# Splitting a sort's wide passes, moving the first step's keys within SBUF, and reordering gathers and scatters in a graph-attention kernel

### What is the reference?

```python
src = concat([edge_index[0], loops]); dst = concat([edge_index[1], loops])
e = leaky_relu(a_src[src] + a_dst[dst], 0.2)
ee = exp(e - segment_max(e, dst)[dst])
alpha = ee / (segment_sum(ee, dst)[dst] + 1e-16)
agg = segment_sum(h[src] * alpha[:, :, None], dst) + b_gat
scores = layernorm(agg).reshape(M, HEADS, NUM_EXPERTS).mean(1)   # M = 16384 nodes
topk_s, topk_i = top_k(scores, 2); w = softmax(topk_s)
out = sum over experts of g * (gelu(x @ W1 + b1) @ W2 + b2)      # g: w where chosen, else 0
```

### What was edited?

- `compare` on full 2560 columns works on at most 1024 columns at once where all go one way and 2048 where directions alternate, so that an operation has at most 512 elements per partition; 640 becomes 512 + 128, and 1280 becomes 512 + 512 + 256.
- The first step's keys go from the sorted list straight to their buffer by DMAs within SBUF, ahead of the store to DRAM and of the search; `new_sources(0, 0)` runs before the first rest passes of the second list. GpSimd's row gathers begin before `find_rows(0, 2)`.
- Both scatters of head terms move into the second half (`(j, u) == (0, 1)`), behind 20 and 36 of its gathers.
- The passes of the second list done within the search are 4, 2, 3 and 4 in place of 4, 6 and 5.

```diff
-REST_IN_WAITS = (4, 10, 15)
+REST_IN_WAITS = (4, 6, 9, 13)
...
+            def first_keys():
+
+                sk, per = sorted_keys[0].bitcast(I32), COLS[0] // (2 * T)
+                whole_, left_ = P // per, P % per
+                put(keyb[0:whole_ * per, 0, 1:], sk[0:whole_], keys_in[0])
+                put(keyb[whole_ * per:, 0, 1:], sk[whole_:whole_ + 1, 0:left_ * 2 * T], keys_in[0])
+                with nc.allow_non_contiguous_dma(reason="one key per run"):
+                    put(keyb[1:whole_ * per + 1, 0, 0:1], sk[0:whole_, 2 * T - 1::2 * T], keys_in[0])
+                    put(keyb[whole_ * per + 1:, 0, 0:1],
+                        sk[whole_:whole_ + 1, 2 * T - 1:(left_ - 1) * 2 * T:2 * T], keys_in[0])
+
             def store_keys(l):
                 sp.wait_ge(keys_final, l + 1)
+                if l == 0:
+                    sp.wait_ge(prev_zero, 1)
+                    first_keys()
...
             store_keys(0)
             sp.wait_ge(keys_stored, 32)
-            sp.wait_ge(prev_zero, 1)
-            for k in (0, 1):
-                load_keys(k, k)
+            load_keys(1, 1)
...
+            begin_half(0, 0, 0)
+            rows_of(0, 0, 10)
             find_rows(0, 2)
-            begin_half(0, 0, 0)
-            rows_of(0, 0, 12)
+            rows_of(0, 10, 18)
             find_rows(0, 3)
-            rows_of(0, 12, 28)
+            rows_of(0, 18, 30)
             pool.wait_ge(rounds_ready, 1)
             rounds = pool.value_load(span_i[0:1, 0:1], min_val=1, max_val=ROUNDS)
             windows(0, 0, rounds, 0)
-            rows_of(0, 28, 44)
+            rows_of(0, 30, 46)
             windows(0, 1, rounds, 0)
-            scatter_starts(0)
-            rows_of(0, 44, T)
-            pool.wait_ge(wide_counted, 1)
-            scatters = pool.value_load(scat_i[0:1, 0:1], min_val=2, max_val=TILES)
-            with pool.Fori(1, scatters) as t:
-                scatter_starts(t)
+            rows_of(0, 46, T)
...
             def half(k, u, j, pair, b):
-                if (j, u) != (0, 0):
+                if (j, u) == (0, 1):
+                    begin_half(k, u, b)
+                    rows_of(2 * b + u, 0, 20)
+                    scatter_starts(0)
+                    rows_of(2 * b + u, 20, 36)
+                    pool.wait_ge(wide_counted, 1)
+                    scatters = pool.value_load(scat_i[0:1, 0:1], min_val=2, max_val=TILES)
+                    with pool.Fori(1, scatters) as t:
+                        scatter_starts(t)
+                    rows_of(2 * b + u, 36, T)
+                elif (j, u) != (0, 0):
                     begin_half(k, u, b)
                     rows_of(2 * b + u)
...
                 if u == 0:
-                    dve.wait_ge(keys_in[b], 32 * (pair + 1))
+                    dve.wait_ge(keys_in[b], 32 * (pair + 1) + (32 if b == 0 else 0))
...
+                if part is None and a.shape[1] == COLS[1]:
+                    width = STAGE // 2 if dir_bit is None else STAGE
+                    for at_ in range(0, COLS[1], width):
+                        end = min(at_ + width, COLS[1])
+                        last = compare(a[:, at_:end], b[:, at_:end], cmp_bit, dir_bit)
+                    return last
...
             sort_levels(0, 0, EXCHANGES)
+            new_sources(0, 0, 0, 0)
             start_rest(0, REST_IN_WAITS[0])
...
             find_blocks(0)
-            new_sources(0, 0, 0, 0)
+            new_sources(0, 1, 0, 0)
             widest_runs()
+            start_rest(REST_IN_WAITS[0], REST_IN_WAITS[1])
             find_rank(0, 2)
-            new_sources(0, 1, 0, 0)
-            start_rest(REST_IN_WAITS[0], REST_IN_WAITS[1])
+            start_rest(REST_IN_WAITS[1], REST_IN_WAITS[2])
             find_rank(0, 3)
...
-            start_rest(REST_IN_WAITS[1], REST_IN_WAITS[2])
+            start_rest(REST_IN_WAITS[2], REST_IN_WAITS[3])
```

More of the change, by code:

```diff
@@ L647, in load_keys @@
                 with nc.allow_non_contiguous_dma(reason="one key per run"):
[L648 to L653, removed]
+                    put(keyb[:, b, 0:1], key_prev[ds(k * STEP_EDGES - 1, STEP_EDGES)].rearrange(
+                        "(p c) -> p c", c=2 * T)[:, 0:1], keys_in[b])
             store_keys(0)
             sp.wait_ge(keys_stored, 32)
-            sp.wait_ge(prev_zero, 1)
-            for k in (0, 1):
-                load_keys(k, k)
+            load_keys(1, 1)
             sp.wait_ge(rank2_ready, 2)
```

### What does the profiler show before the change?

How to read it: one execution, slowest core, us unless ns; L and a number is a source line. 1 busy time by engine, 2 the same in 40 slices (tenths; PEclk the granted TensorE clock), 3 DMA queues, 4 the chain that set the end, 5 groups by cost and what they waited for, 6 DMA issues and landing times.

```text
span 2793.6 us, 22244 instructions
## 1 busy us (share of the span) xinstructions
PE 1006.5 (36%) x4867; PEld 678.1 (24%) x4867; DVE 2192.0 (78%) x4223; ACT 779.9 (28%) x1624; POOL 1263.3 (45%) x1234
## 2 busy tenths in 40 slices
PE   6777777399711100893455523350000000000000
PEld 3554555266411100562333312230000000000000
DVE  5899898999999989999899898996644313832888
ACT  3555554244311100342333422231100000000443
POOL 0000000000000045777777777777777777736740
PEclk8777666599855555996777767675555555555555
DMA  2222323992100021231322323114212122343686
GB/s 58 66 71 76 76 70 112 377 109 78 57 0 0 0 21 24 69 84 38 54 54 57 47 38 58 27 42 61 37 20 24 21 19 15 45 44 83 193 253 216
DMA packets 257720, 195.08 MB, mean 70 GB/s; under 512 B 101592, under 2 KB 207445, under 8 KB 257239
## 3 DMA queue, kind: packets, MB, share of 16 engines
q1 hardware_dynamic: 189766, 114.21, 18.1%
q0 software_dynamic: 44544, 37.27, 8.6%
q10 hardware_dynamic: 23314, 42.60, 4.6%
HBM read 94.51 MB, written 99.73 MB: 70 GB/s over the span
## 4 chain that ended last, share of the span: by engine, by line
POOL 39%; DVE 22%; issue 15%; DVEq 11%; PE 6%; DMA 4%; ACT 2%; ACTq 0%; POOLq 0%; SPq 0%
POOL sb_rows_g L809 36%; DVE sb_xi L1714 4%; DVE sb_xi L1707 3%; PE bank L965 2%; DVE sb_inv L1414 2%; DVEq L1723 2%; DVE sb_hid_y L1549 2%; DVEq L1445 2%; DVEq L1435 2%; DVE sb_stats L1387 1%; DVE sb_xi L1762 1%; DVE sb_xi L1739 1%; DVE sb_y_new L2295 1%; POOL sb_agg L809 1%; DMA out_x<-sb_y_new 1%
## 5 line engine op out<-in xcount | busy, mean ns | idle before, releaser
L809 POOL DMA_INDIRECT sb_rows_g<-scr_node,sb_srcs x1024 | 1055.3, 1031 | 312.1 <-issue 311.8
L1714 DVE TENSOR_TENSOR sb_xi<-sb_xi 128x128 f32<-128x128 f32 (+4 forms) x744 | 374.0, 568 | 26.9 <-ACT sb_xi L1202 16.1
L1031 PE MATMUL bank<-sb_ident,sb_xi 128*128 128x128 f32 x448 | 94.9, 388 | 520.6 <-DVE sb_xi L1714 283.0
L1052 PE MATMUL bank<-sb_w,sb_hid_y 128*128 128x128 f32 x2048 | 262.6, 281 | 0.0
L1042 PE MATMUL bank<-sb_tnT_in,sb_w 128*128 128x512 f32 x512 | 232.7, 607 | 58.5 <-DVE sb_sinks L1914 33.1
L1052 PEld LDWEIGHTS bank<-sb_w,sb_hid_y 128*128 128x128 f32 x2048 | 238.2, 191 | 29.0 <-issue 29.0
L809 POOL DMA_INDIRECT sb_hid_y<-scr_level,sb_row_at x8 | 7.8, 974 | 511.3 <-DVE sb_row_at L1473 509.2
L1707 DVE TENSOR_TENSOR sb_xi<-sb_xi 128x768 f32<-128x768 f32 (+3 forms) x232 | 219.3, 945 | 14.8 <-issue 1.3
L1225 ACT ACTIVATE sb_hid_y<-bank,sb_b1c 128x512 f32<-128x512 f32 x256 | 164.4, 690 | 227.4 <-PE bank L1042 225.0
L805 POOL DMA_DIRECT2D scr_adst_at_starts<-sb_zeros x1 | 1.0, 1002 | 487.0 <-DMA sb_xi<-in_L_ffn_edge_index 487.0
L1708 DVE TENSOR_TENSOR sb_xi<-sb_xi 128x768 f32<-128x768 f32 (+3 forms) x232 | 218.4, 941 | 0.0
(11 more groups left out here) (346 smaller groups left out, 2194.6 us busy)
## 6 DMA issues: line engine op xcount, KB each, us to landing
scr_expert_out<-sb_y_new ACTq DMA_DIRECT2D x64, 512.0 KB, 3.8
sb_y_in<-scr_expert_out SPq DMA_DIRECT2D x32, 1024.0 KB, 6.7
scr_state<-sb_zeros POOLq DMA_DIRECT2D x6, 3072.0 KB, 40.3
sb_rows_g<-scr_node,sb_srcs POOLq DMA_INDIRECT x1024
scr_state<-sb_state SPq DMA_DIRECT2D x16, 768.0 KB, 6.1
scr_tnT<-sb_tnT SPq DMA_DIRECT2D x34, 256.0 KB, 2.0
sb_tnT_in<-scr_tnT ACTq DMA_DIRECT2D x34, 256.0 KB, 2.7
sb_xa<-in_x SPq DMA_DIRECT2D x64, 128.0 KB, 2.5
```

What stands on the lines that cost most here:

```text
L809: pool.indirect_dma_start(to, None, table, bass.IndirectOffsetOnAxis(ap=index, axis=0), **kw).then_inc(s, 16)
L1031: last = pe.transpose(bank[b][:, m * P:(m + 1) * P], src[:, (4 * b + m) * P:(4 * b + m + 1) * P], ident[:, :])
L1052: last = pe.matmul(po[:, e * C:(e + 1) * C], hid[u][:, 2 * e + a, r * P:(r + 1) * P], w2[:, e, a], start=FA, stop=e == EXPERTS - 1 and a == 1)
L1714: last = dve.tensor_tensor(vb[:, :, d, :, c], va[:, :, d, :, 0], va[:, :, d, :, 1], ALU.min if c == d else ALU.max)
```

### How fast was the old version?

| | before |
|---|---|
| median of 3 runs | 2792.33 us (2790.22 to 2794.08) |
| profiled execution | 2795.37 us, span 2793.6 us |
| VectorE (DVE) busy | 2192.0 us (78%) |
| GpSimd (POOL) busy | 1263.3 us (45%) |
| TensorE (PE) busy | 1006.5 us (36%) |
| ScalarE (ACT) busy | 779.9 us (28%) |
| chain that ended last, by engine | POOL 39%; DVE 22%; issue 15%; DVEq 11%; PE 6%; DMA 4% |

### What did the forecast say?

GpSimd's row gathers were taken to set the time from 990 to about 2470 us. Early start, scatter waits and gather relief summed to 61 us, taken as 56 for a likely wait: 2736 us, range 2714 to 2764.

### Faster or slower?

Change in run time: -0.41%.

The change makes the kernel a little faster: 2779.43 us (12 runs) against 2792.28 us for the kernel before (12 runs), 12.9 us less; the ratio is 0.9959, with a 95% interval of 0.9942 to 0.9976. 56 us had been forecast.

The account below looks back on a forecast made before the run.

Parts of the forecast that it names:

- The early start of the gathers: After the first list's keys are final at 990 us: keys moved within SBUF start row gathers at about 996, gaining 10 us.
- The waits ahead of the scatters: GpSimd's two data waits before head-term scatters: placed 20 and 36 gathers later, they go, gaining about 21 us.
- The relief of the gathers by shorter operations: GpSimd's gathers beside VectorE's 640 and 1280 operations: at 1.35 us each after the split, they save 14 and 18 us.
- VectorE's price: VectorE before the second list is sorted: splitting 640 and 1280 operations adds about 50 us of work.
- The slack of VectorE: Gather buffers, freed about 110 us before GpSimd takes them: 50 us more work and 60 us earlier gathers use that up.
- a wait of some microseconds: GpSimd waiting for VectorE once the 110 us gather-buffer lead is used up: called likely; sum 61 us, gain taken 56.

### Why was the prediction wrong: the gain was made on GpSimd and waited away at one store?

The forecast was 2736 us, 56 us faster; the kernel took 2779.43 us, 12.9 faster. The main cause is a wait of 57.9 us that the forecast didn't have: GpSimd, ahead of time, stops in front of the store of a mended row (terms of an earlier step that GpSimd fetches, VectorE corrects and GpSimd stores back), which VectorE makes later than before. With that store and its fetch placed one half step later, and nothing else touched, the change takes 2726.3 us, 64.2 under the kernel before.

**The early start of the gathers: right.** The forecast took 10 us from moving the keys within SBUF. From the first list's keys being final to the first indirect operation it was 17.0 us before and is 7.3 after: 9.7 us. The first row gather, which had to wait for a search, came 23.4 us after the keys and comes 9.0 us after them now.

**The waits ahead of the scatters: right.** The forecast took 21 us. They were 21.4 us and are 0.6 us of issue now. The two together brought GpSimd to the store 31.5 us earlier: 836.7 us after the keys against 868.2, with the rest of the change in place and the wide passes left whole.

**The relief of the gathers by shorter operations: right in kind and size.** The forecast was 32 us. With the split as the only change GpSimd came to the store 31.8 us earlier, and between two kernels that differ in the split alone and don't wait there it was worth 37.0 us (2763.26 against 2726.3). The timeline after shows wide passes on VectorE in pieces of 512 and 256 (start us, us, engine, line, operation):

```profile
1250.69 0.69 DVE L1727 TENSOR_TENSOR sb_xi<-sb_xi 128x512 f32<-128x512 f32 x1
1251.30 0.68 DVE L1728 TENSOR_TENSOR sb_xi<-sb_xi 128x512 f32<-128x512 f32 x1
...
1253.11 0.46 DVE L1727 TENSOR_TENSOR sb_xi<-sb_xi 128x256 f32<-128x256 f32 x1
...
1253.97 0.69 DVE L1727 TENSOR_TENSOR sb_xi<-sb_xi 128x512 f32<-128x512 f32 x1
...
1257.25 0.69 DVE L1727 TENSOR_TENSOR sb_xi<-sb_xi 128x512 f32<-128x512 f32 x1
```

and the gathers on GpSimd beside them:

```profile
1250.37 1.06 POOL L817 DMA_INDIRECT sb_rows_g<-scr_node,sb_srcs  x1 [0.30 <-issue]
...
1254.36 1.12 POOL L817 DMA_INDIRECT sb_rows_g<-scr_node,sb_srcs  x1 [0.30 <-issue]
...
1258.30 1.06 POOL L817 DMA_INDIRECT sb_rows_g<-scr_node,sb_srcs  x1 [0.30 <-issue]
1259.67 0.94 POOL L817 DMA_INDIRECT sb_rows_g<-scr_node,sb_srcs  x1 [0.30 <-issue]
```

An indirect operation takes 0.94 to 1.12 us there, and one starts every 1.33 us (1250.37 to 1259.67). Beside the pieces of 512 and 128 that operations of 640 have become, single gathers still take up to 1.26 us, but on average one starts every 1.35 us (984.50 to 995.31). Before, it was every 1.55 us beside operations of 640 elements (1.16 and 1.33 us in turn) and every 1.48 beside 1280. There the gathers kept step with VectorE, one to each operation: two of each take the same 2.96 us.

```profile
1499.57 1.49 DVE L1707 TENSOR_TENSOR sb_xi<-sb_xi 128x1280 f32<-128x1280 f32 x1
1500.62 1.26 POOL L809 DMA_INDIRECT sb_rows_g<-scr_node,sb_srcs  x1 [0.30 <-issue]
...
1502.18 1.10 POOL L809 DMA_INDIRECT sb_rows_g<-scr_node,sb_srcs  x1 [0.30 <-issue]
1502.54 1.49 DVE L1707 TENSOR_TENSOR sb_xi<-sb_xi 128x1280 f32<-128x1280 f32 x1
1503.58 1.26 POOL L809 DMA_INDIRECT sb_rows_g<-scr_node,sb_srcs  x1 [0.30 <-issue]
```

The Trainium skill, in "SBUF — State Buffer", section "SBUF: two separate sides", says that an operation of VectorE with two SBUF inputs and a GpSimd operation that reads SBUF exclude each other on a shared port pair, and that the one that comes second waits for the whole operation. Gathers that keep step with VectorE's operations of 1280 agree with it. So does one that started 0.28 us behind the first operation of such a train (at 1830.24 us, before): it took 2.02 us and ended 0.89 us after the second operation had begun. No run here isolated the port.

**VectorE's price: right in kind, too large.** The forecast gave VectorE 50 us more work. When it mended the row of step 1 it was 25.4 us late with the whole change (861.1 against 835.7) and 22.9 us with the split alone, and over the whole kernel its busy time rose by 34.5 us. Before, a pass in operations of 1280 came every 2.96 us (1829.96 to 1832.92); after, in six pieces, every 3.28 us (1253.97 to 1257.25), for a piece of 512 lasts 0.69 us but the next one starts after 0.61. So durations overstate the price; how the 50 us were added up the forecast doesn't say.

**The slack of VectorE: the step that failed.** The forecast held that VectorE frees a gather buffer about 110 us before GpSimd takes it, and named no other tie between the two; for "a wait of some microseconds" it took 5 us off its sum of 61. The buffers weren't the trouble: with the store moved away, VectorE still had the sources of every half after the first ready 22.6 us or more ahead. But there is a second and closer tie, the mended row. From step 4 on, GpSimd stores the mended row of step k - 3 behind the gathers of step k's first half, and VectorE mends it at the start of step k - 1's second half. So at step 4 the store needs VectorE to be at most two half steps behind GpSimd, where the buffers let it be three behind when the next half's gathers start, and VectorE's half steps have the sort in them there. The slack at the store was 32.4 us in the kernel before: VectorE was done at 1825.62 us of the profile, and GpSimd came at 1858.06. It never showed as a wait, so a list of waits couldn't warn of it; it is read from the code and from two times in the timeline.

With that slack the sum comes out. GpSimd gained 64.1 us up to the store. It could use only the 32.4 us of slack, less the 25.4 us by which VectorE came later: 7.0 us. Measured from store to store it was 6.5 us (862.0 against 868.5), and 2.8 us came behind it, 9.3 in this profile; the median of the runs is 12.9.

It also follows that the parts don't add. The early gathers and later scatters without the split gain 19.6 us (2770.95 against 2790.54), since GpSimd then arrives only 4.6 us ahead of the mend. The split alone gains 8.0 us (2782.51 us, within its noise), and both together 11.1 against the same runs. Once the first part has used up the slack, the split's relief is waited away and its price on VectorE counts: by the medians it costs 8.5 us (2779.43 against 2770.95). The two ratios' intervals overlap (0.9942 to 0.9976 and 0.9909 to 0.9955), though ten of the twelve runs with the split are slower than the slowest of the six without it. With the store and its fetch half a step later the split gains 37.0 us, and there the intervals lie far apart.

What stays open: with the wide passes left whole, GpSimd starts the store 26.3 us early after its wait of 5.5 us, and the end comes 22.6 us early in the profile; with the store moved as well it passes the old place 30.3 us early, and the end comes 25.0 us early. Some 4 to 5 us are lost on the way. More gathers then run beside the sort, at their slower pace, which would explain such a loss, but it wasn't isolated.

### What carries over to other kernels?

Before a gain on one engine is counted, list every wait in its instruction list, those that cost nothing today too, and read from the timeline how long each releaser had been done: the smallest of these slacks, less whatever the change adds to the releaser, bounds what a gain ahead of it is worth. Here a wait that cost 0 us before took 57.9 of the 64.1 us gained ahead of it. And a small store or fetch that nobody needs soon shouldn't stand in the middle of an in-order queue of gathers: moving one such pair by half a step was worth 53.1 us (2779.43 to 2726.3).

### What did the runs show of the hardware?

- A GpSimd gather of 128 rows took 0.94 us at its shortest, and the next one started 0.30 us behind it. Beside VectorE operations with two SBUF inputs one started every 1.33 us at pieces of 512 and 256, every 1.55 at 640 and every 1.48 at 1280. Shorter pieces on VectorE were worth 37.0 us to a kernel bound by such gathers.
- Short operations of VectorE overlap: 512 elements last 0.69 us but start 0.60 us apart, 640 elements last 0.82 us and came 48 in 36.65 us, 0.76 apart. The price of splitting is therefore less than durations say: 0.32 us for a pass of two operations of 1280 made into six. The Trainium skill, in "VectorE: DVE Perf Modes", section "The TRN2 errata — SBUF-src ops pay a fixed extra latency per instruction", has (N + 151)/0.96 ns for an fp32 `tensor_tensor` add of N elements, 691 ns at 512: the trace agrees for one operation's duration (0.69 us).
- The time until the first list is sorted varies between executions: its keys were final at 975.49 to 989.90 us in six profiles, and at 975.49 and 984.37 us in two whose instructions are the same up to there. A difference between two profiles has to be counted from a point behind that.
